# One more threshold trial and seven ranks instead of fifteen in the wide tiles of a top-128 attention

**Profile.** One profiled execution on the slowest core, in us unless ns is written; L12 is line 12 of the kernel. 1 busy time (PEld: TensorE's weight loads), 2 busy tenths in 40 slices (PEclk: granted clock), 3 DMA queues, 4 the chain that ended last, 5 costly groups with the idle time before them and its releaser, 6 DMA issues. The chain is left out here.

```text
span 2247.6 us, 28370 instructions
## 1 busy us (share of the span) xinstructions
PE 1761.3 (78%) x8844; PEld 661.1 (29%) x8844; DVE 1580.5 (70%) x3338; ACT 1529.3 (68%) x2868; POOL 609.7 (27%) x739
## 2 busy tenths in 40 slices
PE   7993557777888887876787777778888789967996
PEld 4562112232223222331223223222322233223332
DVE  6662667868887887844666797788688777755455
ACT  3442888878776888476887887887688837844441
POOL 5663333433432340010322353334233000000000
PEclk9996567889988999998999889998899999987997
DMA  3547421000000000003324000000000000011002
GB/s 115 179 114 159 61 32 29 10 21 20 10 10 20 17 29 8 3 27 47 38 38 90 29 10 20 20 17 4 30 1 1 1 2 19 1 48 48 0 1 75
DMA packets 81735, 78.87 MB, mean 35 GB/s; under 512 B 10368, under 2 KB 77568, under 8 KB 81456
## 3 DMA queue, kind: packets, MB, share of 16 engines
q1 hardware_dynamic: 81584, 77.05, 14.9%
HBM read 47.87 MB, written 28.57 MB: 34 GB/s over the span
## 5 line engine op out<-in xcount | busy, mean ns | idle before, releaser
L841 DVE CUSTOM_DVE_ANT_0 work<-ring,work 128x1024 bf16<-128x1024 f32 (+7 forms) x768 | 670.7, 909 | 187.0 <-PE ring L1208 173.5
L1001 ACT ACTIVATE prob<-ring 128x1024 f32<-128x1024 f32 (+3 forms) x552 | 475.4, 884 | 270.2 <-PE ring L1134 266.5
L1132 PE MATMUL ring<-Q,K 99*128 99x512 bf16 (+3 forms) x1280 | 437.3, 372 | 98.0 <-ACT prob L1001 45.0
L1208 PE MATMUL ring<-K,Q 96*128 96x512 bf16 (+3 forms) x1264 | 361.4, 377 | 136.5 <-DVE mx L841 46.9
L969 POOL TENSOR_TENSOR sc<-sc,relu 128x512 f32<-128x512 f32 (+3 forms) x234 | 270.6, 1156 | 548.3 <-DVE relu L830 343.2
L1134 PE MATMUL ring<-maskT,hide 128*128 128x512 fp8e4 x960 | 349.9, 373 | 0.0
L1076 ACT ACTIVATE unread<-sc,small 128x256 fp8e4<-128x256 f32 (+14 forms) x240 | 301.2, 1255 | 7.8
L1151 PE MATMUL pO<-prob,V 128*32 128x512 f32 (+3 forms) x2208 | 273.8, 571 | 20.5 <-ACT prob L1001 17.3
L1132 PEld LDWEIGHTS ring<-Q,K 99*128 99x128 bf16 x1280 | 125.1, 102 | 365.4 <-ACT prob L1001 131.5
L1208 PEld LDWEIGHTS ring<-K,Q 96*128 96x128 bf16 x1264 | 92.5, 100 | 466.7 <-DVE mx L841 181.2
L1121 PE MATMUL ring<-kiT,qi_t 64*128 64x512 f32 (+3 forms) x624 | 173.5, 636 | 59.0 <-DMA qi_t<-qi_scratch 34.2
(11 more groups left out here) (165 smaller groups left out, 2316.2 us busy)
## 6 DMA issues: line engine op xcount, KB each, us to landing
qk_parts<-stage SPq DMA_DIRECT2D x16, 768.0 KB, 7.4
K<-qk_parts SPq DMA_DIRECT2D x48, 256.0 KB, 10.2
Q<-qk_parts SPq DMA_DIRECT2D x192, 64.0 KB, 2.4
xn<-x_dram SPq DMA_DIRECT2D x8, 512.0 KB, 6.9
qi_scratch<-qi SPq DMA_DIRECT2D x8, 512.0 KB, 3.1
xg<-x_dram SPq DMA_DIRECT2D x8, 512.0 KB, 4.0
x_scratch<-xg SPq DMA_DIRECT2D x8, 512.0 KB, 2.9
x<-x_scratch SPq DMA_DIRECT2D x8, 512.0 KB, 5.4
```

Source lines behind the costliest of these rows:

```text
L841: dve.tensor_tensor_reduce(out=junk[:, c % 2, 0:w], in0=view(key, w), in1=bias[:, k * PW:k * PW + w], scale=1.0, scalar=-3.0e38, op0=ALU.a ...
L1001: act.activation(prob_at(u, j, p)[:, :, c0:GW], ring[slot][:, :, c0:GW], ACT.Exp, scale=float(DK) ** -0.5).then_inc(taken["exp"], 1)
L1132: mm = pe.matmul(r[:, a, c0:GW], keys(g, h, j * P, P), Q99[g % 2][:, h, c0:GW], start=True, stop=later)
L1208: mm = pe.matmul(r[:, c // 512, 0:cw], Q99[g % 2][0:KR, h, t * P:(t + 1) * P], (first_keys[:, h, :] if u == NT else keys(g, h, k * PW + c, ...
```

**Timings so far.**

- median of 3 runs: 2261.51 us (2258.26 to 2265.01)
- profiled execution, its own time: 2249.7 us
- its span in the trace: 2247.6 us
- PE, DVE, ACT, POOL busy: 1761.3, 1580.5, 1529.3, 609.7 us
- share of the span: 78%, 70%, 68%, 27%
- ACT counts of line 1076, 240 of them: 301.2 us, mean 1255 ns

**Task.**

```python
# x: (2, 2048, 256), layer norm first; H=16 heads of 16, HI=4 index heads of 64, K=128
dots = jnp.einsum('bthd,bsd->bths', qi, ki)
idx_scores = (jax.nn.relu(dots) * wi[:, :, :, None]).sum(axis=2)
masked_scores = jnp.where(causal[None], -jnp.inf, idx_scores)
_, top_idx = jax.lax.top_k(masked_scores, K)          # ties: the lower index
allow = ...                                           # True at top_idx
scores = jnp.einsum('bthd,bshd->bhts', q, k) / jnp.sqrt(DK)
scores = jnp.where(allow[:, None], scores, -jnp.inf)
attn = jax.nn.softmax(scores, axis=-1)
out = jnp.einsum('bhts,bshd->bthd', attn, v).reshape(b, s, D) @ w_o.T
# x = x + out, then layer norm and three cycles of a small coupling network (not touched)
```

**Modification.** Tiles of 1152 columns and more (`fine`, tile numbers 8 to 15 of each batch) get nine trials instead of eight. For these the ranks go from fifteen to seven, and the removal (`match_replace`) and the second `max` are left out. The counts on the semaphore `counted` now differ by tile, and the constant for the last half step has two columns.

```diff
@@ -45,8 +45,9 @@
 TRIALS = 8
 SPREAD = 4.7
 MEAN_OF = 512
-COUNTS = 3 + TRIALS + 1
 RANKS = 15
+FEW_RANKS = 7
+FINE_FROM = 8
 CYCLES = 3
 CHOOSE_US = 6 / 960
 EARLY = 3
...
@@ -99,7 +100,7 @@
         pairs = [("a", j, p) for j in range(self.blocks(a[0])) for p in range(2)] if a else []
         maxima = [("m", h, k) for h in range(H) for k, _ in self.parts(u)] if u < NTB else []
         dots = [("d", k, hp) for _, k, hp in self.dots(u + 2)]
-        passes = [("c", k) for k in range(COUNTS)] if u + 1 < NTB and self.tile(u + 1) else []
+        passes = [("c", k) for k in range(self.counts(u + 1))] if u + 1 < NTB and self.tile(u + 1) else []
         first = min(len(pairs), round(self.width(u) * CHOOSE_US / PAIR_US)) if u < NTB else 0
         soon = EARLY if u < NTB else len(passes)
 
...
@@ -177,6 +178,16 @@
 
     def by_vector(self, u, j, p):
         return self.tail(u) and (2 * j + p) % 4 in ((1, 2, 3) if u >= NTB else (1, 3))
+
+    def fine(self, u):
+
+        return self.tile(u) >= FINE_FROM
+
+    def trials(self, u):
+        return TRIALS + self.fine(u)
+
+    def counts(self, u):
+        return 3 + self.trials(u) + 1
 
     def attend(self, u):
         return ((u - GT) // GT, (u - GT) % GT) if u >= GT else None
...
@@ -649,6 +660,10 @@
         def scored(u, j):
 
             return st.slot[("exp", u, j, 1)][1]
+
+        def counted_before(u):
+
+            return sum(st.counts(v) for v in range(u) if st.tile(v))
 
         def nth(u):
 
...
@@ -784,7 +799,7 @@
                         dve.memset(bias[:, 0:n], 0.0).then_inc(bias_done, 1)
                         return
                     scores, rest = sc[:, u % 2, 0:n], work[:, 0:n]
-                    dve.wait_ge(counted, COUNTS * nth(u))
+                    dve.wait_ge(counted, counted_before(u + 1))
                     if u >= 1:
                         dve.wait_ge(filled["mask"], u)
 
...
@@ -792,11 +807,13 @@
                     link(dve.tensor_scalar(is_rank[:], ranks, rank[:, 0:1], None, ALU.is_equal))
                     link(dve.scalar_tensor_tensor(rest, above[:, 0:n], BELOW, scores, ALU.mult, ALU.min))
                     link(dve.max(out=best[:, 0:8], in_=rest))
-                    link(dve.match_replace(out=rest, in_to_replace=best[:, 0:8], in_values=rest, imm_value=TAKEN))
-                    link(dve.max(out=best[:, 8:16], in_=rest))
+                    r = FEW_RANKS if st.fine(u) else RANKS
+                    if not st.fine(u):
+                        link(dve.match_replace(out=rest, in_to_replace=best[:, 0:8], in_values=rest, imm_value=TAKEN))
+                        link(dve.max(out=best[:, 8:16], in_=rest))
                     for a in range(2):
-                        link(dve.tensor_tensor(picked[:, a, :], is_rank[:], best[:, a:a + RANKS], ALU.mult))
-                    link(dve.tensor_reduce(last2[:], picked[:], AX.X, ALU.add))
+                        link(dve.tensor_tensor(picked[:, a, 0:r], is_rank[:, 0:r], best[:, a:a + r], ALU.mult))
+                    link(dve.tensor_reduce(last2[:], picked[:, :, 0:r], AX.X, ALU.add))
 
                     dve.tensor_tensor(bad[:], last2[:, 1:2], last2[:, 0:1], ALU.is_ge).then_inc(bad_done, 1)
                     link(dve.tensor_scalar(bias[:, 0:n], scores, last2[:, 0:1], HIDE, ALU.is_lt, ALU.mult))
...
@@ -889,7 +906,8 @@
                 dve.memset(zero_bias[:], ZERO).then_inc(consts_set, 1)
                 dve.memset(nothing[:], 0.0).then_inc(consts_set, 1)
                 dve.wait_ge(consts_set, 3)
-                dve.memset(last_half[:], 0.5 ** (TRIALS + 1)).then_inc(consts_set, 1)
+                for a in range(2):
+                    dve.memset(last_half[:, a:a + 1], 0.5 ** (TRIALS + a + 1)).then_inc(consts_set, 1)
                 for e in st.dots(0) + st.dots(1):
                     weigh(*e)
                 for u in range(st.n):
...
@@ -1046,19 +1064,19 @@
                     else:
                         link(act.activation(side[:], f[:, u % 2:u % 2 + 1], ACT.Sign, bias=minus_most[:, st.tile(u):st.tile(u) + 1]))
                         link(act.activation(v[:], side[:], ACT.Identity, bias=v[:, 0:1], scale=0.5 ** (k + 1)))
-                    if k == TRIALS:
-                        link(act.activation(v[:], v[:], ACT.Identity, bias=last_half[:, 0:1]))
+                    if k == st.trials(u):
+                        link(act.activation(v[:], v[:], ACT.Identity, bias=last_half[:, int(st.fine(u)):int(st.fine(u)) + 1]))
                     link(act.activation(at[:], v[:], ACT.Identity, bias=curve[:, 1:2], scale=curve[:, 0:1]))
                     link(act.activation(minus_t[:], at[:], ACT.Identity, scale=v[:, 0:1]))
 
                 def count(u, k):
 
                     n = min(st.width(u) - P, MEAN_OF) if k == 2 else st.width(u)
-                    c = COUNTS * (nth(u) - 1) + k
+                    c = counted_before(u) + k
                     if k == 0:
                         act.wait_ge(causal_done, nth(u))
-                        act.wait_ge(consts_set, 4)
-                    if k == COUNTS - 1 and u >= 1:
+                        act.wait_ge(consts_set, 5)
+                    if k == st.counts(u) - 1 and u >= 1:
                         act.wait_ge(bias_done, u)
                     if c:
                         act.wait_ge(counted, c)
...
@@ -1073,7 +1091,7 @@
                     elif k == 2:
                         ins = act.activation(off, scores, ACT.Abs, accum_out=sides[:, 2:3], saturate=False)
                     else:
-                        ins = act.activation(above[:, 0:n] if k == COUNTS - 1 else off, scores, ACT.Sign, bias=minus_t[:, 0:1],
+                        ins = act.activation(above[:, 0:n] if k == st.counts(u) - 1 else off, scores, ACT.Sign, bias=minus_t[:, 0:1],
                                              accum_out=f[:, u % 2:u % 2 + 1], saturate=False)
                     ins.then_inc(counted, 1)
 
```

More of the change, by code:

```diff
@@ L562, in attention @@
         best = sb("best", [P, 16], FP32)
-        small = iter(range(25))
-        row = sb("small", [P, 25], FP32)
+        small = iter(range(26))
+        row = sb("small", [P, 26], FP32)
         def columns(n):
@@ L587, in attention @@
         at = columns(1)
-        last_half = columns(1)
+        last_half = columns(2)
         minus_t = columns(1)
@@ L946, in set_range @@
                     n = st.width(u)
-                    pool.wait_ge(counted, COUNTS * (nth(u) - 1) + 3)
+                    pool.wait_ge(counted, counted_before(u) + 3)
                     link(pool.tensor_scalar(exceeds[:], sides[:, 0:2], most(n), None, ALU.is_gt))
```

**Forecast.** TensorE's fixed attention pairs were taken to pace the check, and no one of VectorE, ScalarE and TensorE to bound the stretch behind the choice alone. Sum: 2261.5 - 3 + 17 = 2275 us, range 2255 to 2400.

**Effect.** New time over old: 1.0081, so slower.

The kernel with the change took 2274.76 us in the median (2269.47 to 2281.30), the kernel before, run beside it, 2259.89 us (2256.59 to 2265.48). The ratio is 1.0081, with a 95% interval of 1.0052 to 1.0110: slower by 12 to 25 us. The ratio says 18 us and the two medians lie 14.9 us apart; both are inside the interval. The profiled execution of the change took 2269.47 us, with a span of 2267.4 us, 19.8 us more than the span before.

A forecast was written before the change was run, and what follows sets the result against it.

The forecast's parts named there:

- The cut on VectorE: In 16 threshold tiles, VectorE loses the removal and second maximum, 58 us in all, hidden behind TensorE's fixed attention pairs.
- a third to a half: Behind the choice, the estimated share of ScalarE's 46 us of added work that shows in the time, 15 to 20 us.
- 3 us of gain: In the choices, first maxima come forward by an estimated 0.2 us a tile, 3 us in all.
- 46 us of new ScalarE work: Behind the choice, one more count and four one-column updates per wide tile, 2.9 us each tile with gaps.
- The long way: A rank above seven sends its tile through 16 rounds, 73 us at 2048 columns, about 55 at 1536; chance 0.4.
- The way to the other side: Check waits for VectorE in most tiles, half of 58 us comes off, ScalarE hides its trials: about 2240 us.

**Why the prediction held.**

The cause of the outcome is the ninth trial on ScalarE. (The choice is the time in which VectorE picks the keys of a tile; towards its end VectorE reads the check, a small result of TensorE with the number of bad rows. The stretch is what follows, until the next choice.) With the trial alone, VectorE's removal and second maximum kept, the kernel took 2273.9 us against 2254.3 before, a ratio of 1.0085; the whole change has 1.0081. With VectorE's cut alone the ratio is 0.9993. The two parts add up to the whole, and one of them is zero within 0.3%.

**The cut on VectorE is nearly off the path.** The prediction said that VectorE's 58 us are hidden behind a fixed number of attention pairs which TensorE sends ahead of the check, and gave 3 us of gain, for maxima that start sooner. The profile shows 59.1 us less VectorE work, and the cut alone no measurable gain (0.9993, interval 0.9969 to 1.0017), which cannot tell 3 us from none. Over the 16 wide tiles VectorE's idle time ahead of the check grew from 19.3 to 85.3 us, by a little more than the whole cut. In the 2048-column tile VectorE waits 5.94 us for the check instead of 1.19, and TensorE reaches the check 12.65 us into the choice either way. This was the step that decided the sign, and one row showed it: a wait for TensorE in front of VectorE's read of the check, with TensorE busy up to it. That row stood for most wide tiles and not for all: in three of the 16 of that trace, both of 1408 columns and one of 1536, the check started within 0.1 us of VectorE's count, so VectorE paced it there. The choices of 1536 columns became up to 1.1 us shorter with the cut, so what small gain there is comes at least in part this way.

**The trial is paid by a third to a half.** The prediction put 46 us of new ScalarE work into the stretches behind the choices, and 15 to 20 us of it into the time. (Half of 46 is 23, so the range written beside "a third to a half" was cut short at the top.) ScalarE's busy time grew by 47.2 us, and the time by 0.81 to 0.85% by the ratios, 18 to 19 us, about two fifths. As a mean that holds, but the share was an estimate from three engines that are each four fifths busy, and that it came out is in part luck: the single steps pay anything from nothing to nearly all. The two stretches behind the 1920-column choices took 103.5 to 105.1 us in sum in three traces without the trial and 109.0 and 109.6 us in two with it, for some 6.3 us of new work. The two behind the 1280-column choices took 87.9 to 90.1 us without it and 89.8 and 89.6 us with it, for some 5 us of work, and the two behind the 1536-column choices 97.2 to 102.1 us and 97.3 and 99.3 us, for some 6 us. With a tenth trial the added price was about 50 us, the whole of its work and more. So the two fifths are not a property of the kernel: they are what is left after the free time that the ninth trial found, largely behind the choices of 1280 and 1536 columns.

**The long way.** The prediction gave 0.4 that some row has a rank above seven, which sends a tile through 16 rounds of maximum and removal, at 55 to 73 us. No instruction of the long way is in the trace of the change. That estimate came from a guess at how many keys fall in the last interval, not from a row, and it is what carried the range up to 2400 us, where nothing happened.

**The way to the other side** was that the check waits for VectorE in most tiles, at about 2240 us. It did so in three of the 16 wide tiles of the first trace of the kernel before, and the cut alone shows that this is worth less than 7 us in sum.

**What the prediction did not have** is TensorE's clock in the choice. The choice was taken as fixed, but the 16 choices were 187.8 us in one trace of the kernel before and 192.2 us in another; the change had 193.1 us. The 14 of them that are not of 1280 columns scatter by about 5 us between executions, with the trial and without it. The other two do not: the two choices of 1280 columns took 8.8 to 9.5 us in each of three traces without the trial and 11.2 to 11.8 us in both traces with it, because TensorE ran at a granted clock of 0.66 to 0.69 instead of 0.89 to 1.00. That is 4.6 us, about a quarter of the cost, and the trial pays it outside the stretch in which it stands.

The Trainium skill's page "ScalarE: Activation LUTs", section "What ACT_TABLE_LOAD costs", states about 280 ns + 0.833 ns an element for an ACTIVATE with one pointer operand as bias, about 1990 ns at 2048 elements. The trace agrees: the trial's count, such an ACTIVATE, took 2.00 us at 2048 columns and 1.58 us at 1536.

**What to carry to other kernels.**

Before a cut on one engine is counted as a gain, look at what that engine waits for right behind it: if it already waits there for another, and that other had been busy, the cut becomes waiting time. Look at every kind of tile, as the widest one need not stand for all. Trading work between engines that are equally busy on average is decided by where each piece stands, and here the piece that went into the stretch where engines share a few slots cost more than the piece that was taken out behind a fixed schedule gave. And the price of one more unit of work says little about the next: here the ninth trial cost two fifths of its own length and the tenth all of it. Last, when sums scatter by as much as the effect, compare the same tile over several traces: what comes back in each of them is not scatter.

**What the runs showed of the hardware.**

The granted TensorE clock in the choice of the 1920-column tile was 0.93 in one execution of the kernel before and 0.80 in another, and the choice took 13.8 and 15.3 us. Where the clock is lost is seen in the lengths of TensorE's matmuls. Timeline in the choice of the 1280-column tile, which begins at 1412.41, of the kernel before:

```profile
1413.37 0.63 PE L1134 MATMUL ring<-maskT,hide 128*128 128x512 fp8e4 x1
...
1415.36 0.63 PE L1173 MATMUL pX<-identf,oT 128*128 128x128 f32 x4 [1.19 <-ACT mT L1022]
1415.83 0.38 PE L1132 MATMUL ring<-Q,K 99*128 99x512 bf16 x1
```

The same of the change, where the choice begins at 1420.87:

```profile
1427.69 0.63 PE L1152 MATMUL ring<-maskT,hide 128*128 128x512 fp8e4 x1
1428.12 0.45 PE L1150 MATMUL ring<-Q,K 99*128 99x512 bf16 x1
1428.40 0.38 PE L1152 MATMUL ring<-maskT,hide 128*128 128x512 fp8e4 x1
```

The same matmul takes 0.63 us at the lower level, 1.2 GHz, and 0.38 us at 2.4 GHz. Windows of the two choices, each split where the granted clock came back, of the kernel before and of the change:

```profile
1412.40:1413.90 1.50, 1.50 (x4) 0.30 (x2) 1.42 (x3) 1.06 (x1) 0.00 (x0) 0.50 0.78 220
1413.90:1421.80 7.90, 6.15 (x34) 2.33 (x33) 6.64 (x11) 7.44 (x12) 0.00 (x0) 1.00 0.08 27
1420.87:1428.20 7.33, 6.20 (x18) 2.56 (x17) 4.83 (x9) 4.62 (x6) 0.00 (x0) 0.50 0.25 75
1428.20:1432.10 3.90, 3.41 (x21) 0.93 (x19) 0.14 (x1) 3.74 (x5) 0.00 (x0) 0.99 0.00 0
```

The clock came back 1.5 us into this choice in the one trace and 7.4 us into it in the other, and the choice was 1.85 us longer (9.45 and 11.30 us). The Trainium skill's page "TensorE: Matmul & The Clock Gate", section "Part 1: The HAM clock gate (the "warmup" mystery)", says that "the default state is throttled, and activity releases the throttle". The traces agree in part: this choice opens low behind waits of TensorE at the end of a step (1.71 us before, 1.21 and 1.71 us with the change), but the one of the 1408-column tile ran at a granted clock of 1.0 throughout in both. In the choices of 1280 columns the late return comes with the ninth trial: 7.4 to 7.6 us into all four choices of the two traces that have it, while in the six choices of the three traces without it the clock was back within 1.9 us or had not fallen. That the added waits at the end of the step ahead put it there is likely and not shown. What moves the clock between two executions of one kernel, as in the 1920-column choice, no run here shows.

When 20 of the 50 pairs of attention scores of each batch were moved from ahead of the check to behind it, the choices shrank by 1.3 us for each pair moved and the 14 stretches grew by 2.3 us for each pair that landed in them. Behind the check VectorE's maxima go round in the same three PSUM slots as the pairs; that this sharing is the reason for the higher price is argued and not shown.
